# Rearranging the graph stage of a graph-and-experts kernel: self product, ranks, lists and one-hots

### Which function is being tuned?

```python
def graph(input, heads, tails, rel, W_self, b_self, W_rel, b_rel):   # N=625, D=512, E=10625 edges
    h_self = input @ W_self.T + b_self
    H_all = jnp.einsum('rod,nd->rno', W_rel, input) + b_rel[:, None, :]   # 2*R = 16 relations
    msg_to_heads = H_all[rel, tails]
    msg_to_tails = H_all[rel + R, heads]
    agg = segment_sum(msg_to_heads, heads, N) + segment_sum(msg_to_tails, tails, N)
    return relu(h_self + agg)
x = x + graph(layernorm(x), src, dst, edge_type_8, W_self, b_self, W_rel, b_rel)
x = x + experts(layernorm(x))        # 16 experts, top 2, gate/up/down of 512 x 1024
```

### What does the change do?

The self product leaves the first block: its weights become a 17th relation, loaded and split in the loop, and its 60 matmuls go into the sums of the messages just ahead of the last span's messages of each tile. The carried sum is kept in fp32 in SBUF (it starts as the self bias, broadcast to all partitions) and is added by VectorE at the end, in place of a split sum that entered by identity matmuls. The rank of an edge comes from one maximum over the PSUM result, into which a matmul adds 2^14 where the edge is in the bucket. The scaling of the first normalization goes from VectorE to ScalarE, and some constants from VectorE to GpSimd. A list column takes two instructions instead of three. The one-hots of the messages are made for five blocks at a time. The messages' pace goes from 2.6 to 3.0 per product, the first list begins at product 1, and there are 10 buffers of gathered rows and one-hots instead of 8.

```diff
-LISTS = ((0, 5.5), (18, 3))
-PACE, START = 2.6, 19
+LISTS = ((1, 5.5), (18, 3))
+PACE, START = 3.0, 19
-ROWS, PARTS, HOTS, OUTS = 8, 5, 8, 4
+ROWS, PARTS, HOTS, OUTS = 10, 5, 10, 4
+HOT_GROUP = 5
...
                     def ranks(k):
-                        link("dve", dve, v.tensor_tensor(ranked[:, 0:n_b].rearrange("p (n b) c -> p n (b c)", b=T),
-                                                         bucket_hot[:, T * n:T * past].rearrange("p (n b) c -> p n (b c)", b=T),
-                                                         p_ranks[0:EP, 0:past - n, 0:T * EC], ALU.mult))
-                        i = v.tensor_reduce(into, ranked[:, 0:n_b].rearrange("p b c -> p c b"), AX.X, ALU.add)
-                        i.then_inc(ranks_taken, 1)
+                        v.tensor_reduce(into, p_ranks[0:EP, 0:past - n, 0:T * EC].rearrange("p n (b c) -> p c n b", b=T),
+                                        AX.XY, ALU.max).then_inc(ranks_taken, 1)
...
+                            m.matmul(p_ranks[0:EP, s - n, 0:T * EC], big16[:], in_span, start=False, stop=False)
...
-                    pe.wait_ge(xt_ready, T)
-                    self_product(0)
-                    self_product(1)
                     ranks(2)
-                    for t in range(2, T):
-                        self_product(t)
...
                                 v.tensor_scalar(lane_hot[:, n % HOT_SETS, k], slot_iota[:], lane[:, d, c:c + 1], None, ALU.is_equal)
-                                for what in range(2):
-                                    i = v.tensor_scalar(told_hot[:, n % HOT_SETS, k, what * wide:(what + 1) * wide], block_iota[:, 0:wide],
-                                                        block_at[:, d, c:c + 1], told[:, d, what, c:c + 1], ALU.is_equal, ALU.mult)
+                                i = v.scalar_tensor_tensor(told_hot[:, n % HOT_SETS, k, 0:2 * wide].rearrange("p (a b) -> p a b", a=2),
+                                                           block_iota[:, 0:wide].unsqueeze(1).to_broadcast([EP, 2, wide]), block_at[:, d, c:c + 1],
+                                                           told[:, d, :, c:c + 1].to_broadcast([EP, 2, wide]), ALU.is_equal, ALU.mult)
...
                             def message(b):
-                                if b >= HOTS:
-                                    dve.wait_ge(block_done, b - HOTS + 1)
-                                v.tensor_scalar(seg_hot[:, b % HOTS], seg_iota[:], seg_of[:, b:b + 1], None, ALU.is_equal)
+                                if b % HOT_GROUP == 0:
+                                    at = slice(b % HOTS, b % HOTS + HOT_GROUP)
+                                    if b >= HOTS:
+                                        dve.wait_ge(block_done, b - HOTS + HOT_GROUP)
+                                    v.tensor_tensor(seg_hot[:, at], seg_iota[:].unsqueeze(1).to_broadcast([P, HOT_GROUP, TP]),
+                                                    seg_of[:, b:b + HOT_GROUP].unsqueeze(2).to_broadcast([P, HOT_GROUP, TP]), ALU.is_equal)
...
-                                then(v.scalar_tensor_tensor(x2[:, t], p_sum[0:TP, t], 0.0, x_sb[:, t], ALU.max, ALU.add))
+                                then(v.tensor_tensor(carry[:, t], p_sum[0:TP, t], carry[:, t], ALU.add))
+                                then(v.scalar_tensor_tensor(x2[:, t], carry[:, t], 0.0, x_sb[:, t], ALU.max, ALU.add))
...
-                            for t in range(T):
-                                m.matmul(p_sum[0:TP, t], ident_r[:], sum_hi[:, t], start=True, stop=False)
-                                m.matmul(p_sum[0:TP, t], ident_r[:], sum_lo[:, t], start=False, stop=False)
+                            def self_product(t):
+                                at, k = slice(t * TP, (t + 1) * TP), (2 * R) % 2
+                                for dc in range(KC):
+                                    if t == 0:
+                                        pe.wait_ge(w_low, KC * 2 * R + dc + 1)
+                                    m.matmul(p_sum[0:TP, t], xt_hi[:, dc, at], wt_hi_sb[:, k, dc], start=False, stop=False)
+                                    m.matmul(p_sum[0:TP, t], xt_hi[:, dc, at], wt_lo_sb[:, k, dc], start=False, stop=False)
+                                    m.matmul(p_sum[0:TP, t], xt_lo[:, dc, at], wt_hi_sb[:, k, dc], start=False, stop=False)
...
                             for t in range(T):
+                                self_product(t)
                                 for k in range(last_in_tile):
                                     message(last_span + t * last_in_tile + k)
```

More of the change, by code:

```diff
@@ L39 @@
 HOT, HOT_SETS = 5, 3
-LISTS = ((0, 5.5), (18, 3))
-PACE, START = 2.6, 19
-LOW, BIASES = 32, 2 * R + 1
-ROWS, PARTS, HOTS, OUTS = 8, 5, 8, 4
-assert BLOCKS % ROWS == 0
+LISTS = ((1, 5.5), (18, 3))
+PACE, START = 3.0, 19
+LOW, BIASES = 32, 2 * R
+WEIGHTS = 2 * R + 1
+BIG = 2.0 ** 14
+ROWS, PARTS, HOTS, OUTS = 10, 5, 10, 4
+HOT_GROUP = 5
+assert BLOCKS % ROWS == 0 and E < BIG
 NX, F = 16, 1024
@@ L165, in build @@
             wt_lo_sb = sb("wt_lo_sb", [P, 2, KC, D], F32R, g)
-            sum_hi = sb("sum_hi", [TP, T, D], F32R, g)
-            sum_lo = sb("sum_lo", [TP, T, D], F32R, g)
+            carry = sb("carry", [TP, T, D], F32, g)
+            first = sb("first", [P, 1], F32, g)
             bias_parts = sb("bias_parts", [LOW + BIASES, D], F32R, g)
             select = sb("select", [LOW + BIASES, BIASES], F32R, g)
-            ident_r = sb("ident_r", [TP, TP], F32R, g)
             router_t = sb("router_t", [P, KC, NX], F32, g)
@@ L232, in _ @@
                     sp.dma_start(x_sb[MAIN:TP], rows[MAIN:TP]).then_inc(x_loaded, 16)
-                    sp.dma_start(w_nat[:, 1], w_self.rearrange("(c p) o -> p c o", p=P)).then_inc(self_w_loaded, 16)
                     sp.wait_ge(edge_consts, 1)
                     for row in (0, LOW):
-                        sp.dma_start(bias_f[row:row + 2 * R], b_rel).then_inc(bias_loaded, 16)
-                        sp.dma_start(bias_f[row + 2 * R:row + BIASES], b_self.rearrange("(a d) -> a d", a=1)).then_inc(bias_loaded, 16)
+                        sp.dma_start(bias_f[row:row + BIASES], b_rel).then_inc(bias_loaded, 16)
                     w_load(sp, 0, first_w_loaded)
+                    for t in range(T):
+                        sp.dma_start(carry[:, t], b_self.rearrange("(a d) -> a d", a=1).to_broadcast([TP, D])).then_inc(carry_loaded, 16)
                     sp.dma_start(router_t[:], router_w.rearrange("(c p) e -> p c e", p=P)).then_inc(small_loaded, 16)
@@ L249, in _ @@
                     sp.wait_ge(small_loaded, 16)
+                    sp.wait_ge(carry_loaded, 16 * T)
                     sp.wait_ge(first_w_loaded, 16)
@@ L266, in _ @@
                     q.tensor_tensor(select[:], ident[0:LOW + BIASES, 0:BIASES], ident[0:LOW + BIASES, LOW:LOW + BIASES], ALU.add)
-                    q.tensor_copy(ident_r[:], ident[0:TP, 0:TP]).then_inc(consts_ready, 1)
+                    q.tensor_scalar(big16[:], ident[0:EP, 0:EP], BIG, None, ALU.mult).then_inc(consts_ready, 1)
+                    for n, (d, low, _, c) in enumerate(SPANS):
+                        if low == 0:
+                            q.memset(held[:, d], float(c * P))
+                            i = q.memset(first_block[:, d], 0.0)
+                    i.then_inc(edge_consts, 1)
+                    q.memset(first[:], 1.0)
                     q.memset(zero_rows[:], 0.0).then_inc(route_consts, 1)
@@ L281, in _ @@
                     q.tensor_copy(tile_iota[:], iota_i[0:1, 0:LISTED])
[L282 to L285, removed]
                 @block.vector
@@ L322, in _, with blocks_and_told @@
                                         bucket_iota[:, 0:n_b].unsqueeze(2).to_broadcast([EP, n_b, EC]), ALU.is_equal).then_inc(hot_ready, 1)
[L323 to L329, removed]
+                    def blocks_and_told():
+                        dve.wait_ge(edge_consts, 3)
+                        v.tensor_scalar(e_rel[:], e_type[:], float(P), None, ALU.mult)
+                        i = v.scalar_tensor_tensor(e_in[:], e_tile[:], -float(TP), e_seg[:], ALU.mult, ALU.add)
+                        for k in range(1, len(SPANS)):
+                            steps_of = [n for n, s in enumerate(SPANS) if s[1] and n - 3 * s[0] == k]
+                            for n in steps_of:
+                                d, _, _, c = SPANS[n]
+                                i = v.scalar_tensor_tensor(first_block[:, d], e_past[:, n], float(T * SPANS[n - 1][3]), first_block[:, d], ALU.mult, ALU.add)
+                                if c != SPANS[n - 1][3]:
+                                    i = v.scalar_tensor_tensor(held[:, d], e_past[:, n], float(P * (c - SPANS[n - 1][3])), held[:, d], ALU.mult, ALU.add)
+                            if steps_of:
+                                link("dve", dve, i)
+                        for d in range(2):
```

(100 more changed lines are left out.)

52 lines of the change are left out of this document (14 added, 38 removed).

### Where does the old version spend its time?

The page is one execution under the profiler, slowest core; times in us unless marked ns, Lnnn a source line. Parts: engine busy times, 40 slices in busy tenths (PEclk is TensorE's granted clock), DMA queues, the critical chain, the costliest instruction groups (busy, mean ns, idle before and its releaser), DMA issues. The chain is left out here.

```text
span 851.3 us, 11485 instructions
## 1 busy us (share of the span) xinstructions
PE 774.7 (91%) x3344; PEld 577.4 (68%) x3344; DVE 661.4 (78%) x1391; ACT 454.3 (53%) x641; POOL 272.4 (32%) x276
## 2 busy tenths in 40 slices
PE   3589989999999999999978758699999999999994
PEld 2466756676666677777744447588888888888883
DVE  6848986788898765555557779998999998999980
ACT  0222223344444545455455355587888878888861
POOL 2200004556656646656667600011111111111101
PEclk9999999999999999999995568699999999999998
DMA  9002436667776777888776617998898999999951
GB/s 269 12 21 90 120 102 201 222 227 239 233 229 197 245 248 240 269 253 261 211 248 192 186 52 259 400 384 299 304 349 289 355 380 379 384 382 374 371 186 25
DMA packets 79624, 206.12 MB, mean 242 GB/s; under 512 B 9559, under 2 KB 9559, under 8 KB 79582
## 3 DMA queue, kind: packets, MB, share of 16 engines
q1 hardware_dynamic: 59854, 144.41, 46.8%
q0 software_dynamic: 19728, 61.23, 25.4%
HBM read 177.80 MB, written 27.80 MB: 242 GB/s over the span
## 5 line engine op out<-in xcount | busy, mean ns | idle before, releaser
L555 POOL DMA_INDIRECT rows_sb<-h_dram,row_of x200 | 219.8, 1099 | 231.1 <-DVE rows_lo L615 102.2
L615 DVE TENSOR_TENSOR rows_lo<-rows_sb,rows_hi 128x512 fp32r<-128x512 f32 x200 | 136.8, 684 | 35.9 <-ACT rows_hi L677 35.8
L671 ACT COPY h_sb<-p_h 125x512 f32<-125x512 f32 x80 | 46.9, 586 | 205.8 <-PE p_h L728 205.8
L726 PE MATMUL p_h<-wt_hi_sb,xt_hi 128*125 128x512 f32 x320 | 135.0, 422 | 0.0
L727 PE MATMUL p_h<-wt_lo_sb,xt_hi 128*125 128x512 f32 x320 | 126.9, 397 | 0.0
L728 PE MATMUL p_h<-wt_hi_sb,xt_lo 128*125 128x512 f32 x320 | 126.9, 396 | 0.0
L677 ACT CAST rows_hi<-rows_sb 128x512 fp32r<-128x512 f32 x200 | 113.1, 620 | 21.5 <-DMA rows_sb<-h_dram,row_of 21.2
L572 DVE TENSOR_TENSOR wt_lo_sb<-w_nat,wt_hi_sb 128x512 fp32r<-128x512 f32 x64 | 44.0, 691 | 78.9 <-ACT wt_hi_sb L665 78.8
L745 PE MATMUL p_sum<-rows_hi,seg_hot 128*125 128x512 f32 x200 | 92.3, 461 | 12.9 <-DVE rows_lo L615 12.1
L592 DVE TENSOR_SCALAR told_hot<-block_iota,block_at,told 125x95 f16<-125x95 f16 (+1 forms) x340 | 90.0, 318 | 0.0
L746 PE MATMUL p_sum<-rows_lo,seg_hot 128*125 128x512 f32 x200 | 85.9, 429 | 0.0
(11 more groups left out here) (239 smaller groups left out, 1402.5 us busy)
## 6 DMA issues: line engine op xcount, KB each, us to landing
stage_up<-in_L_ffn_up_w SPq DMA_DIRECT2D x32, 1024.0 KB, 7.1
stage_gate<-in_L_ffn_gate_w SPq DMA_DIRECT2D x30, 1024.0 KB, 8.5
stage_down<-in_L_ffn_down_w SPq DMA_DIRECT2D x30, 1024.0 KB, 7.7
h_dram<-h_sb SPq DMA_DIRECT2D x80, 224.0 KB
w_nat<-in_L_gnn_W_rel SPq DMA_DIRECT2D x17, 1024.0 KB, 8.3
rows_sb<-h_dram,row_of POOLq DMA_INDIRECT x200, 4.5
h_dram<-h_sb SPq DMA_DIRECT2D x80, 26.0 KB
stage_gate<-in_L_ffn_down_w SPq DMA_DIRECT2D x2, 1024.0 KB, 9.0
```

Of the source, the lines that this page charges most:

```text
L555: nc.gpsimd.indirect_dma_start(rows_sb[:, b % ROWS], None, h_dram[0:1 + made(n) * TP], bass.IndirectOffsetOnAxis(ap=row_of[:, b:b + 1].bit ...
L615: v.tensor_tensor(rows_lo[:, b % PARTS], rows_sb[:, b % ROWS], rows_hi[:, b % PARTS].bitcast(F32), ALU.subtract).then_inc(part_lo, 1)
L671: s.copy(h_sb[:, i % OUTS], p_h[0:TP, i % 2]).then_inc(h_taken, 1)
L726: m.matmul(o, xt_hi[:, dc, at], wt_hi_sb[:, j % 2, dc], start=False, stop=False)
```

### How fast was the old version?

| | |
|---|---|
| time, median of 3 runs | 855.98 us (853.78 to 857.99) |
| the profiled execution: its own time / span of its trace | 853.46 us / 851.3 us |
| mean granted TensorE clock | 0.95 |
| TensorE, VectorE, ScalarE, GpSimd busy | 91%, 78%, 53%, 32% |
| first matmul of the loop | 60.4 us |
| first message matmul / last one | 147.9 us / 494.8 us |
| copy of the first product / of the last (L671) | 66.4 us / 434.8 us |
| DMA moved | 206.12 MB, mean 242 GB/s |

### Faster or slower?

New time over old: 1.0139, so slower.

The changed kernel takes 867.7 us (median of 10 runs, 864.99 to 871.51) against 856.46 us for the kernel before: a ratio of 1.0139 (95% interval 1.0111 to 1.0166). It is slower by 11 to 12 us, or 1.4%, clear of the noise, where 45 us less were forecast.

A forecast was written before the change was run, and what follows sets the result against it. VectorE was taken to bound the first list, TensorE the later loop, gathers the tail. Terms of -17 -12 +12 +5 -30 = -42 us, and about 3 us less from the clock, gave 811 us, range 796 to 830.

The forecast's parts named there:

- The loop starts 17 us earlier: Ahead of the loop: self matmuls and VectorE work move out, so the loop starts at about 43 us instead of 60.4.
- 12 us less while the first list is built, since VectorE sets the pace there: First list, 19 products in 87 us: VectorE, 19.1 of 20 us busy, sets the pace; two-instruction columns save 12 us.
- 24 messages move in and cost 12 us: Later loop, TensorE full: pace 3.0 instead of 2.6 moves about 24 messages from the tail, adding 12 us.
- Bursts cost 5 us of stalls: Loop: pace outruns the relations made, so messages come in bursts (19 at product 57), a gather taking 1.07 us: plus 5 us.
- The tail is 30 us shorter: Last product to last message: 30 us instead of 60, with 20 messages left, some 10 us latency and self matmuls in gaps.
- 3 us from the clock: Whole kernel: about 3 us less because the clock falls for a shorter time.
- The way to slower that was named: Loop: bursts starve, some 45 messages each costing 1.3 us of TensorE waiting, eating the gain: 866 us; chance of slower 0.03.

### Why was the prediction wrong?

The measured outcome is 11 us slower in the medians (867.7 against 856.5 us, ratio 1.0139). Its main cause is the pace of 3.0 messages per product (a message is a block of 128 rows that GpSimd gathers from stored products, that ScalarE and VectorE split, and that two matmuls add to its node tile). With that constant alone put back to 2.6, the changed kernel took 833.3 us (ratio 0.971); with that constant alone raised in the old kernel, it took 874.9 us against 856.0 (ratio 1.0216). At 3.0 the counter of messages runs past what the stored relations allow, stands still for up to five products, and then asks for 9, 19 and 14 messages at once at products 42, 57 and 67. GpSimd may gather none of a burst's new rows before the last product is stored that these rows can come from: it waits 61.7 us for the products' stores (0.6 us before). The three steps between one product's copy and the next took 15.0, 26.0 and 19.8 us instead of 4.8, 4.4 and 4.8. With the same messages spread over the following products, four at most to each, the kernel took 847.1 us: 21 us less.

The prediction was a sum of terms that gave 811 us. Each, in the two traces:

- *The loop starts 17 us earlier.* Right: 20.6 us. It expected the reductions to keep their 2.8 us; read from PSUM they took 1.47 us.
- *12 us less while the first list is built, since VectorE sets the pace there.* Wrong: 2.2 us between product 0 and product 20. Most steps were 3.8 us before and stayed 3.8 us. The busy share of VectorE (19.1 of 20 us) was taken for a limit, but 13 product matmuls (3.3 us) and 5 list matmuls (0.5 us) fill 3.8 us on TensorE. The count was off too: 21 products, not 19, lie between the loop's first matmul at 60.4 us and the first message at 147.9, so a product took 4.2 us and not 4.6. VectorE's busy time fell to 16.7 us in the same 20 us, and what got shorter were mainly the few steps of 4.4 to 5.7 us. With VectorE's old instructions for the list columns and the messages' one-hots put back into the changed kernel the stretch took 82.1 us against 78.2 (one trace of each), so the new ones bring some 4 us there, a third of what was forecast.
- *24 messages move in and cost 12 us.* As reckoned: 24 more messages (85 for 61) between products 56 and 79, at 0.47 us each, are 11.3 us. This is the rate of the rows, not a measurement by itself.
- *Bursts cost 5 us of stalls.* This is the step that failed, and it carries the outcome. The same stretch, with the bursts at 57 and 67, grew by 44.4 us, so about 33 us are stalls; the stretch from product 41 to 56, with the burst at 42, grew by 11.5 us, and that from 20 to 41, without a burst, by 11.6 us. That is some 56 us in place of 5. The 33 us are the pace's: the stretch is as long with the old VectorE instructions (150.7 and 150.6 us). Of the other 23, all but about 3 are the second cause below: with the old instructions the two stretches grew by -0.1 and 3.2 us. The prediction had found the burst of 19 at product 57 and named the duration of a gather, but gave no working for its 5 us. The first gather has to wait for the store of product 54, which leaves five starts before product 57 is done (about 332.2 us). The gathers of the burst start 1.36 us apart, not 1.07 (that was the duration of one), and the first rows can be split only 4.7 us after their gather starts. What then counts is a step of 26.0 us, 22.6 more than a product without messages takes (3.4), for 19 messages: 1.19 us each. The clock's part was left out: it fell to 0.50 in the burst, and the first nine weight matmuls of the product behind it went at 0.43 us each instead of 0.23.
- *The tail is 30 us shorter.* 22.9 us (70.1 to 47.2 us from the last product's copy to the logits); to the last message it took 38.9 us where 30 were expected. The 10 us of latency in this term stood in no row: from the issue of product 54's store to the first split of a row that depends on it, 7.9 us passed.
- *3 us from the clock.* No row isolates it: what the clock did in the tail is in the term above (0.65 to 0.67 from 490 to 500 us, 1.00 around it, where before it was 0.50 from 456 to 490 us), and behind the logits the kernel is 1.2 us shorter.

The sum with the measured terms is -20.6 - 2.2 + 11.3 + 56 - 22.9 - 1.2 = +20.4 us, the difference of the two spans (20.6 us). The medians are only 11 us apart, because the traced execution was a long one of its kernel. If that excess lies in the stalls, which no trace shows, they are nearer to 47 us than to 56 in a usual execution. The way to slower that was named, bursts that eat the gain at 1.3 us of waiting for each of 45 messages and 866 us, is what happened: it was given 0.03. It deserved more, because the bursts could be counted from the source and the price of a gather stood in the profile. That its 866 us came so close to 867.7 is in part luck: some 12 us of the measured time have the following cause, which no rival named.

The second cause was missing from the prediction. The new VectorE instructions (one wide instruction in place of two for a list column, one for the one-hots of five blocks in place of five), meant to save time, hold up the gathers while lists are built. With the two-instruction list column undone alone, at pace 3.0, the kernel took 860.9 us; with the one-hots of five blocks undone as well, 855.5 us, no different from the kernel before (ratio 1.0008). So the two together cost 11 to 12 us at this pace. At 2.6 they cost nothing measurable (833.3 and 835.0 us): in the traces they win 4.3 us in the first 20 products and lose 5.2 us in the next 21. A likely reason, worked out and not tested, is that three gathers per product at 1.5 us plus 0.3 between them are 5.4 us, longer than a product's 4.8 us, while 2.6 are 4.7. The trace of the changed kernel shows the hold. First GpSimd:

```profile
154.44 3.21 POOL L537 DMA_INDIRECT rows_sb<-h_dram,row_of  x1 [0.30 <-issue]
157.95 3.75 POOL L537 DMA_INDIRECT rows_sb<-h_dram,row_of  x1 [0.31 <-issue]
162.01 0.95 POOL L537 DMA_INDIRECT rows_sb<-h_dram,row_of  x1 [0.30 <-issue]
...
248.71 6.28 POOL L537 DMA_INDIRECT rows_sb<-h_dram,row_of  x1 [0.30 <-issue]
```

and VectorE in the same microseconds:

```profile
157.93 0.43 DVE L577 SCALAR_TENSOR_TENSOR told_hot<-block_iota,block_at,told 125x210 f16<-125x210 f16 x1
158.28 1.28 DVE L604 TENSOR_TENSOR rows_lo<-rows_sb,rows_hi 128x512 fp32r<-128x512 f32 x2
159.49 0.80 DVE L599 TENSOR_TENSOR seg_hot<-seg_iota,seg_of 128x625 fp32r<-128x625 f32 x1
160.21 0.68 DVE L604 TENSOR_TENSOR rows_lo<-rows_sb,rows_hi 128x512 fp32r<-128x512 f32 x1
162.17 0.69 DVE L558 TENSOR_TENSOR wt_lo_sb<-w_nat,wt_hi_sb 128x512 fp32r<-128x512 f32 x1 [1.29 <-ACT wt_hi_sb L656]
```

and in those of the longest gather:

```profile
248.69 0.43 DVE L577 SCALAR_TENSOR_TENSOR told_hot<-block_iota,block_at,told 125x210 f16<-125x210 f16 x1
249.04 0.80 DVE L599 TENSOR_TENSOR seg_hot<-seg_iota,seg_of 128x625 fp32r<-128x625 f32 x1
249.76 3.09 DVE L604 TENSOR_TENSOR rows_lo<-rows_sb,rows_hi 128x512 fp32r<-128x512 f32 x5
252.77 0.80 DVE L599 TENSOR_TENSOR seg_hot<-seg_iota,seg_of 128x625 fp32r<-128x625 f32 x1
253.49 0.68 DVE L604 TENSOR_TENSOR rows_lo<-rows_sb,rows_hi 128x512 fp32r<-128x512 f32 x1
```

A gather takes 0.95 us when nothing is in its way. The one that starts at 157.95 us ends at 161.70, 0.81 us after an unbroken row of instructions with two inputs from SBUF has ended (160.89 us); the one at 248.71 ends at 254.99, 0.82 us after such a row (254.17 us). This is the rule in this trace: each of the 17 gathers over 2 us between 130 and 290 us ended 0.81 to 0.83 us after the end of such a row, and so did each of the 17 in the kernel with the list column put back. In the old kernel a short instruction with a single such input stands between two of the long ones:

```profile
147.01 0.28 DVE L611 TENSOR_SCALAR seg_hot<-seg_iota,seg_of 128x125 fp32r<-128x125 f32 x1
147.20 0.68 DVE L615 TENSOR_TENSOR rows_lo<-rows_sb,rows_hi 128x512 fp32r<-128x512 f32 x1
147.80 0.28 DVE L611 TENSOR_SCALAR seg_hot<-seg_iota,seg_of 128x125 fp32r<-128x125 f32 x1
```

and no gather of its whole trace took longer than 1.95 us. That one started at 237.19 us, where two long ones did stand together (237.04 to 238.32 us), and it too ended 0.82 us after them. Not every gather that starts in such a row is held to its end: some of 1.0 to 1.5 us lie inside one, as at 335.41 us (1.04 us).

The Trainium skill (SBUF — State Buffer, section "Who interferes with whom") says that a VectorE instruction with two inputs from SBUF contends with a GpSimd instruction that reads SBUF, and that whichever comes second waits. The runs agree: 1.10 us a gather with the single-input forms, 1.50 us with the two-input forms, and the gathers that waited began just after a row of two-input instructions had begun (157.95 after 157.93 us, 248.71 after 248.69). The same section infers that a tensor_tensor doesn't hold the descriptor work of a DMA up; here the longest gathers run under tensor_tensor instructions, and the measurement decides. What in the gather has to wait (its reading of the indices, for one) was not tried.

### What carries over to other kernels?

A rate at which work is released must be held against what it depends on, item by item: write out how many items each step asks for. A cap that is reached early turns the rate into pauses and bursts, and a burst runs at the speed of the slowest producer, here a gather each 1.25 us or more for 0.47 us of TensorE, with the fallen clock on top. A busy share of 95% on an engine is no proof that it sets the pace; the step time against the other engine's sum is, as here 3.8 us both before and after. And where GpSimd issues gathers, fewer and wider VectorE instructions with two inputs from SBUF can cost more than they save: here they closed the gaps between the others, and the longest gathers waited for the end of a whole row.

### What did the runs show of the hardware?

- A VectorE maximum over 1275 values a partition straight from PSUM took 1472 ns, where the sum over as many from SBUF, in the same order of reading, took 2822 ns.
- An indirect gather of 128 rows of 2 KB took 0.94 to 0.95 us on GpSimd undisturbed, and up to 6.28 us under an unbroken row of VectorE instructions with two inputs from SBUF; all 17 gathers over 2 us (130 to 290 us of the changed kernel) ended 0.81 to 0.83 us after the end of such a row. In the kernel before, where at most two such instructions stood together, none took longer than 1.95 us.
- A gather could start 3.2 and 2.9 us after the two stores it depends on were issued (322.67 and 323.01 to 325.87 us), and its rows could be split 4.7 us after that (330.56 us).
- TensorE, fed a message each 1.3 to 1.4 us, had its clock granted at 0.50 from 344 us on, and the product behind the burst ran nine of its twelve weight matmuls at 0.43 us each before it came back to 0.23.
